# Products of the identity by itself on TensorE, before and beside the first 24 score tiles of a two-layer decoder

**Profiler page.** How to read it: one execution, slowest core, us unless ns; L and a number is a source line. 1 busy time by engine, 2 the same in 40 slices (tenths; PEclk the granted TensorE clock), 3 DMA queues, 4 the chain that set the end, 5 groups by cost and what they waited for, 6 DMA issues and landing times.

```text
span 573.9 us, 11107 instructions
## 1 busy us (share of the span) xinstructions
PE 436.2 (76%) x3686; PEld 267.3 (47%) x3686; DVE 372.6 (65%) x1448; ACT 276.2 (48%) x673; POOL 280.1 (49%) x546
## 2 busy tenths in 40 slices
PE   2465888887888988989898999889896663138770
PEld 1242444443564655646464655444343541138760
DVE  6932766799869787797869676577712288704441
ACT  2212126767738576675757465676664231102220
POOL 8154633655546767466565666555201000225874
PEclk9999999999989999999999999999998755567886
DMA  7013441343441313324141321328100400012332
GB/s 182 16 28 93 112 122 37 93 122 86 105 120 31 121 59 93 107 74 121 31 120 48 104 58 57 86 72 231 60 3 2 146 2 0 0 16 37 38 38 22
DMA packets 50792, 41.49 MB, mean 72 GB/s; under 512 B 5976, under 2 KB 45360, under 8 KB 50736
## 3 DMA queue, kind: packets, MB, share of 16 engines
q1 hardware_dynamic: 46742, 38.41, 24.4%
q0 software_dynamic: 2816, 2.10, 2.8%
q10 hardware_dynamic: 1178, 0.27, 0.2%
HBM read 24.60 MB, written 15.77 MB: 70 GB/s over the span
## 4 chain that ended last, share of the span: by engine, by line
PE 42%; DVE 28%; POOL 9%; ACT 9%; issue 7%; DMA 4%; POOLq 0%; SPq 0%; ACTq 0%; DVEq 0%
PE pv_ps L1086 7%; DVE mx L1455 5%; PE st_ps L1071 5%; PE work_ps L1151 5%; ACT probs_all L799 4%; PE st_ps L1058 4%; DVE junk L1459 3%; POOL out L697 3%; PE score_ps L1045 3%; PE work_ps L998 2%; DMA out<-zT_all,ids 2%; DVE ei L1590 2%; PE work_ps L1025 2%; PE work_ps L1013 1%; PE work_ps L983 1%
## 5 line engine op out<-in xcount | busy, mean ns | idle before, releaser
L799 ACT ACTIVATE probs_all<-st_ps 128x512 f32<-128x512 f32 x256 | 143.1, 594 | 47.0 <-PE st_ps L1071 46.1
L1459 DVE CUSTOM_DVE_ANT_0 junk<-score_ps,mask 128x256 bf16<-128x256 f32 x256 | 94.4, 418 | 42.0 <-PE score_ps L1045 41.5
L1045 PE MATMUL score_ps<-stk_all 48*128 48x256 bf16 x512 | 93.1, 290 | 12.3 <-DVE mx L1455 10.1
L1455 DVE TENSOR_REDUCE mx<-score_ps 128x2 f32<-128x512 f32 x128 | 83.6, 679 | 27.3 <-PE score_ps L1045 26.2
L1071 PE MATMUL st_ps<-stk_all 51*128 51x256 bf16 x512 | 83.0, 277 | 8.3 <-ACT probs_all L799 7.2
L1086 PE MATMUL pv_ps<-probs_all,vx 128*18 128x256 f32 x1024 | 68.6, 386 | 0.0
L1071 PEld LDWEIGHTS st_ps<-stk_all 51*128 51x128 bf16 x512 | 37.1, 95 | 50.2 <-issue 26.8
L1045 PEld LDWEIGHTS score_ps<-stk_all 48*128 48x128 bf16 x512 | 35.2, 97 | 31.3 <-DVE mx L1455 23.0
L1058 PE MATMUL st_ps<-mbias,identb 128*128 128x512 bf16 x128 | 43.0, 384 | 8.4 <-ACT probs_all L799 6.2
L589 POOL TENSOR_SCALAR shift<-mv_all 128x2 f32<-128x2 f32 x40 | 9.5, 237 | 67.6 <-DVE mv_all L1334 67.1
L753 ACT ACTIVATE z_all<-x_all,shift,inv_root 128x128 f32<-128x128 f32 x64 | 27.8, 490 | 17.2 <-POOL shift L592 17.1
(11 more groups left out here) (327 smaller groups left out, 995.8 us busy)
## 6 DMA issues: line engine op xcount, KB each, us to landing
stk_all<-kscr SPq DMA_DIRECT2D x32, 192.0 KB
stk_all<-qscr SPq DMA_DIRECT2D x32, 192.0 KB
hotw<-hotscr SPq DMA_DIRECT2D x8, 512.0 KB, 4.5
kscr<-kparts SPq DMA_DIRECT2D x16, 192.0 KB, 2.1
qscr<-qparts SPq DMA_DIRECT2D x16, 192.0 KB, 2.1
kscr<-kparts SPq DMA_DIRECT2D x16, 128.0 KB, 2.1
qscr<-qparts SPq DMA_DIRECT2D x16, 128.0 KB, 2.1
ctx_in<-in_ctx SPq DMA_DIRECT2D x8, 128.0 KB, 3.5
```

Of the source, the lines that this page charges most:

```text
L799: act.activation(probs[n % 12][:, :, :], st_ps[n % 2][:, :], ACT.Exp, scale=SCALE).then_inc(exp_done, 1)
L1045: ins = mm(score_ps[n % 2][:, S * i:S * i + S], qst[k % 3][r0:r0 + MROW, t, P * qt:P * qt + P], kst[k % 3][r0:r0 + MROW, t, :], start=True ...
L1455: dve.tensor_reduce(mx[k % 2][:, qt, 2 * pair:2 * pair + 2], s2, AX.X, ALU.max).then_inc(s_maxed, 1)
L1459: ins = dve.tensor_tensor_reduce(junk[m % 2][:, i, :], s2[:, i, :], mask[:, qt, :], 1.0, -3.0e38, ALU.mult, ALU.max, mx[k % 2][:, qt, h:h ...
```

**Starting point.**

- median of 3 runs: 575.35 us (573.02 to 576.4)
- profiled execution: 575.62 us, span 573.9 us
- PE, busy: 436.2 us (76%)
- VectorE (DVE), busy: 372.6 us (65%)
- ScalarE (ACT), busy: 276.2 us (48%)
- GpSimd (POOL), busy: 280.1 us (49%)
- chain that ended last: PE 42%, DVE 28%, POOL 9%, ACT 9%, issue 7%, DMA 4%

**Task.**

```python
x = x + ssm(layernorm(x))                          # diagonal state space: drive, scan, read
x = x + cross_attention_0(layernorm(x), ctx)       # 16 heads of 8
x = x + hash_experts(layernorm(x))                 # 8 experts, one per token
x = x + sign_attention(layernorm(x))               # causal, sigmoid
x = x + cross_attention_1(layernorm(x), ctx, mask) # 16 heads of 8, masked
x = x + gated_experts(layernorm(x))                # 8 experts, top 256 tokens each

def cross_attention(z, ctx):
    q, k, v = heads(z @ Wq.T + bq), heads(ctx @ Wk.T + bk), heads(ctx @ Wv.T + bv)
    return merge(softmax(q @ k.T / sqrt(8)) @ v) @ Wo.T + bo
```

**Modification.** A function `busy(n)` issues n matmuls of the float32 identity (128 x 128) by itself into the first 128 columns of the bank `st_ps[1]`, which nothing has used yet and nothing reads until the second pass overwrites it. At step -29 it is called with 14, at step -26 with 4, each time ahead of the state-space, query and key items of that step; and with 1 after each score tile 0 to 23, that is, as long as the tile of the second pass beside it has a negative number. No other engine's work and no wait is changed.

```diff
+FILL = {-29: 14, -26: 4}
+FILL_TILE = 1
...
+            def busy(n):
+
+                for _ in range(n):
+                    mm(st_ps[1][:, 0:P], ident[:, :], ident[:, :], start=True, stop=True)
+
             for step in range(FIRST, END):
                 if step % 2 == 0:
...
                             st_tile(n)
                         if 0 <= n + LEAD < NTILE:
                             score_tile(n + LEAD)
+                            if n < 0:
+                                busy(FILL_TILE)
                 for n in due_quad(step, AT["pv"]):
                     values(n)
...
                 for k in due(step, AT["att_proj"], SLOTS):
                     project_attention(k)
+                busy(FILL.get(step, 0))
                 for b in due_early(step, "ssm_turn", "ssm", B):
                     z_turn(NSSM, b, z_ssm[b % 2], "ssm_turn")
```

**Estimate beforehand.** With TensorE fast, VectorE was taken to bound the 38.6 us score and first attention stretch at 33 us, saving about 5.5 us through to the end: from 575.35 us to 570 us, range 565 to 574.5.

**After the run.** The kernel now needs 1.4% more time.

The changed kernel took 583.48 us (median of 4 runs, 578.79 to 586.19) where the kernel before took 575.25 us: ratio 1.0144, 95% interval 1.0088 to 1.0201. It became slower. The profiled execution took 586.19 us, with a span of 584.4 us.

What follows compares the result with a forecast made beforehand.

Steps and rivals of the forecast that it cites:

- 14 products at step -29 fit into TensorE's wait of 4.14 us and raise the clock about 40 us earlier: Before the scores: the early products fill idle TensorE, make about 5 us uninterrupted work, bring the fast level some 40 us earlier.
- the 3.6 us set down for them: Time claimed for the 14 early products at step -29, at 2.07/8 = 0.26 us each on slow TensorE.
- the fast level then lasts through the score tiles: Score and first attention tiles, 54 to 92.6 us: TensorE's 33.2 us shrink to 18.6, plus 3.5 of filling: 22.1 us.
- the rival of the forecast: Fast level absent or lost before the scores: 28 products of 0.26 us add 7.2, partly hidden; about 579 us; slower 0.10.
- a product costs 0.145 us fast and 0.26 us slow: Price per filling product on TensorE: 24 beside score tiles add 3.5 us fast; 14 early ones take 3.6 us slow.
- VectorE sets the pace once TensorE is fast, and 5.5 us are saved: Score and first attention tiles, 54 to 92.6 us: VectorE's 27.5 busy us take 33 us, saving about 5.5 us.

**Why the prediction was wrong.**

**The main cause.** The changed kernel took 583.48 us against 575.25 because TensorE, raised to its fast level by the early products, fell back to the slow one at 58.9 us, among the first score tiles, and did not rise again before about 96.5 us; in between each product beside a score tile stood on the chain with 0.72 us, and the first tile of the second pass, behind all 24 products, came 10.96 us later. The size fits, as an estimate: 19 slow products at 0.72 us are 13.7 us, of which 2.3 us went into TensorE's waits for VectorE, which shrank from 3.58 to 1.25 us in this stretch. Leaving the 24 products out gave 574.69 us; the 24 alone, without the early ones, 584.41 us. Keeping them, and filling the wait of 1.25 us, ahead of the fifth score tile, with four more, gave 573.03 us with the level held. So the loss needs both: the slow level and the products that run at it.

**That 14 products at step -29 fit into TensorE's wait of 4.14 us and raise the clock about 40 us earlier: right, the fit by luck.** Four matmul records behind them took 0.60 us where they had taken 1.09, and with only the 18 early products in place the time was unchanged (574.69 us, ratio 1.0002). But the 3.6 us set down for them counted 14 matmuls where the trace has 28; at the slow price of 0.26 us that is 7.2 us. They took 4.73 us, and held up the item behind by 0.25 us only, because the level rose while they ran.

**That the fast level then lasts through the score tiles: wrong, and this is the step that failed.** The forecast took the level as gained once it had come, and put the loss among its rivals only for a time before the scores. It was lost in the sixth score tile, at 58.9 us, 1.0 us behind a wait of 1.25 us for VectorE; from there to the second pass a tile with its product took 1.26 us in place of 0.74. Where that wait comes from is in VectorE's timeline of the changed kernel (L1469 takes the maxima, L1447 is a state-space scan):

```profile
54.36 1.28 DVE L1469 TENSOR_REDUCE mx<-score_ps 128x2 f32<-128x512 f32 x2
55.55 1.69 DVE L1447 TENSOR_TENSOR_SCAN ssm_all<-rdec,ssm_all 128x256 f32<-128x256 f32 x2
57.17 2.57 DVE L1469 TENSOR_REDUCE mx<-score_ps 128x2 f32<-128x512 f32 x4
```

VectorE stands in two scans for 1.69 us between the maxima of tiles 1 and 2 (counted from 0), both score banks are full, and TensorE has to wait. The wait was there before the change, 1.35 us long and at the slow level:

```profile
57.94 1.20 PE L1045 MATMUL score_ps<-stk_all 48*128 48x256 bf16 x4 [1.35 <-DVE mx L1455]
```

With the early products alone TensorE is done sooner and it is 1.80 us. The Trainium skill, "TensorE: Matmul & The Clock Gate", section "A second HAM failure mode: psum-queue depth-cycling", says that frequent short idle times of TensorE between groups of matmuls can let its clock swing between the two levels. The traces agree in kind: with 1.08 to 1.80 us idle at this place the level was lost between 56.5 and 60.2 us in five traces, with 0.18 or 0.37 us idle there it stayed in two.

**That slower comes about if the level is lost before the scores: named, with a chance of 0.10.** It was the rival of the forecast, at 579 us. What happened is nearly this, in the sixth score tile, and dearer: 583.48 us, since a product cost more than the rival's 0.26 us.

**That a product costs 0.145 us fast and 0.26 us slow: about a third of what it is.** Measured, a product with both its records shows as 0.49 us fast and 0.79 us slow, with 0.72 us on the chain at the slow level. A factor of two is the count: it was of records, and a float32 product is two, so the 14 products of the burst show as 28. The rest is that a product between two bfloat16 tiles took longer than one in a row: with two per tile, the second added only 0.22 us (a tile every 0.96 us in place of 0.74). Why, no run shows. With bfloat16 products, one record of 0.29 us, the same schedule took 575.67 us although its clock fell as well.

**That VectorE sets the pace once TensorE is fast, and 5.5 us are saved: not so.** With the wait filled and the level held, the first tile of the second pass came only 2.2 us earlier (77.44 against 79.61 us). From 58 us to that tile TensorE did not wait for VectorE at all: a tile with its product took 0.74 us of TensorE, and it was busy 12.20 of the 14 us from 66 to 80 us, against 12.08 before. The products took back most of what the fast level gave. With two products per tile the level held too, that tile came at 82.12 us, and the kernel took 574.08 us, no better than before. The best of these runs, with the wait filled, is 0.26% under before, with an interval of 0.9942 to 1.0006 that includes no change.

What stays open is why the level is lost at one place and not at another. The length of the wait alone does not decide it. With a full matrix in place of the identity the clock fell 0.25 us into the wait; with a second burst later and nothing beside the tiles it fell as the wait began. And further on in the second pass the same waits (0.84, 0.20 and 0.20 us) stand ahead of the same items in the kernel before and in the changed one; the first trace kept the fast level there, the second lost it (a state read of 1.16 us against 2.06 us):

```profile
140.96 0.28 PE L1045 MATMUL score_ps<-stk_all 48*128 48x256 bf16 x1 [0.84 <-DVE mx L1455]
143.46 1.16 PE L998 MATMUL work_ps<-wT,ssm_all 128*128 128x128 f32 x8
```

```profile
149.34 0.28 PE L1051 MATMUL score_ps<-stk_all 48*128 48x256 bf16 x1 [0.84 <-DVE mx L1469]
152.55 2.06 PE L1004 MATMUL work_ps<-wT,ssm_all 128*128 128x128 f32 x8
```

With one product per tile and no rise ahead TensorE was busy for 26 us on end and stayed slow; what in the mix of score tiles and products decides it was not tried. Nor was it tried whether four more products at another place would have kept the level as well as those in the wait did.

**What to carry to other kernels.**

Filling TensorE for its clock has to be judged as two things, what raises the level and what keeps it: look for the first wait behind the rise, find which engine makes it, and fill that wait before filling anything that stands on the chain. Go by more than one execution, since a level that held in one trace was lost in another behind the same waits. Products beside work that is on the chain were paid in full once the level was lost, so count their matmul records (two for a float32 product here) and price them at the slow level. And when the engine that is to be sped up is filled as full as it was slow, the gain is gone even if the clock does what was hoped for.

**What the runs showed of the hardware.**

A full TensorE was not a fast TensorE: with products beside the tiles alone it was, in the trace, busy 26.00 of 26.00 us (54 to 80 us) and a product took 0.79 us throughout, while 14 products on end, from 66.07 us in the run with a second burst, brought the level up before they were over. Such a burst does not take the same time in every trace: the same 14 products at step -29 took from 3.76 us (full matrix beside the tiles) to 5.33 us (bfloat16 beside the tiles). What the products beside the tiles multiply made no difference (583.87 us with a full matrix, 583.48 with the identity). And the granted clock of these traces reads 1.00 from the start until the first change is recorded, also where durations show the slow level: the eight matmul records of a state read took 2.07 us at 83 us in the kernel before, under a clock of 1.00, and 1.16 us at 104 us.
